# A Mamba and local-attention kernel: packed step products, query sums on GpSimd, and another way in for group 1

## The edit

- The rank product of a group (256 to 16) is computed in four parts, each half of the tokens and half of the 256 inputs, into four blocks of 32 output partitions. The step product (16 to 256) takes its two token halves from the two halves of the partitions; it also sums the two input halves.
- The token shift of a group before the feed-forward part takes three products over all tiles of the group, where there were two or three per tile.
- POOL adds the sine part and multiplies by the norm for queries and keys together (1024 columns), in place. PE transposes the result once. The exponential has no scale any more, and its bias is the row maximum itself, so the step exp_bias is gone.
- Group 1 uses the A banks for its first four products in place of Y, and these steps, and its convolution, stand among group 0's states in the orders. u, gate and delta have two buffers each; hu and th are gone, their values are kept in u and delta.
- Masks and rotary tables are prepared later (inside the DVE order), and the transfers of weights are issued in another order, more of them by SP. Two memsets move from DVE to POOL. ACT loads two function tables by hand at the start.
- All five orders are written anew.

```diff
+EARLY = (1,)
...
 def banks_of(step, args):
+    if step in ("u_in", "gate_in", "rank", "step_in"):
+        return "A" if args[0] in EARLY else ""
     banks = HOLDS.get(step, "")
     return "Y" if banks == "B" and args[0] in LATE else banks
...
-        dt1_w = sb("dt1_w", [P, HALF, RANK])
-        dt2_w = sb("dt2_w", [RANK + 1, DI])
+        dt1_w = sb("dt1_w", [P, HALF, PART])
+        dt2_w = sb("dt2_w", [P, DI])
...
-        hu = sb("hu", [P, HALF * SEQS, SEQ])
-        th = sb("th", [P, HALF * SEQS, SEQ])
-        gate = sb("gate", [P, HALF * SEQS, SEQ])
-        u = sb("u", [P, HALF * SEQS, SEQP])
+        gate = sb("gate", [P, 2, HALF * SEQS, SEQ])
+        u = sb("u", [P, 2, HALF * SEQS, SEQP])
         du = sb("du", [P, HALF * SEQS, SEQP])
-        delta = sb("delta", [P, HALF * SEQS, SEQ])
-        dt1_s = sb("dt1_s", [RANK + 1, TOK])
+        delta = sb("delta", [P, 2, HALF * SEQS, SEQ])
+        dt1_s = sb("dt1_s", [P, TOK // 2])
...
+            pool.memset(qkT[:, :, :, 0:WIN], 0.0)
+            pool.memset(v_even[:, :, :], 0.0).then_inc(zeros_late, 1)
...
-            def exp_bias(q):
-                if q >= 2:
-                    pool.wait_ge(prob_sb, 2 * (q - 1))
-                pool.wait_ge(rn_sb, q + 1)
-                pool.wait_ge(max_sb, q + 1)
-                pool.tensor_tensor(nbias[:, q % 2, :], nmax[:, q % 2, :], rn[:, q % 2, 0:HEADS], ALU.mult).then_inc(nmax_sb, 1)
-
             def rotate(q):
                 pool.wait_ge(rope_mul, 2 * q + 2)
-                if q:
-                    pool.wait_ge(qkT_ps, 2 * q)
-                pool.tensor_tensor(kr[:, :], qkc[:, q % 2, 1, :], qks[:, q % 2, 1, :], ALU.add).then_inc(rope_add, 1)
+                both_qk = qkc[:, q % 2].rearrange("p a x -> p (a x)")
+                pool.tensor_tensor(both_qk, both_qk, qks[:, q % 2].rearrange("p a x -> p (a x)"), ALU.add).then_inc(rope_add, 1)
                 pool.wait_ge(rope_add, q + 1)
                 pool.wait_ge(rn_sb, q + 1)
-                pool.tensor_tensor(heads(kr[:, :]), heads(kr[:, :]),
-                                   rn[:, q % 2, HEADS:].unsqueeze(2).to_broadcast((P, HEADS, DH)),
+                all_heads = heads(both_qk)
+                pool.tensor_tensor(all_heads, all_heads, rn[:, q % 2, :].unsqueeze(2).to_broadcast((P, 2 * HEADS, DH)),
                                    ALU.mult).then_inc(qk_sb, 1)
...
-                    act.wait_ge(y_ps, 2 * HALF * g)
-                act.activation(u[:, both(g), 1:], hu[:, both(g), :], ACT.Silu).then_inc(u_sb, 1)
+                act.activation(u[:, g % 2, both(g), 1:], u[:, g % 2, both(g), 1:], ACT.Silu).then_inc(u_sb, 1)
             def silu_gate(g):
-                if g:
-                    act.wait_ge(mo_ps, g)
...
+                act.wait_ge(d1_ps, 2 * HALF * (g + 1))
+                act.activation(dt1_s[:, 0:n], entry(g)[0][:, 0:n], ACT.Identity, bias=col("dt1_b")).then_inc(d1_sb, 1)
             def softplus(g):
                 load_table(EXP_AND_LN)
-                if g:
-                    act.wait_ge(delta_sb, g)
-                for h in range(HALF):
-                    act.wait_ge(z_ps, HALF * g + h + 1)
-                    act.activation(th[:, ab(g, h), :], seqs(bk(Y[h], g)), ACT.Abs).then_inc(za_sb, 1)
-                act.wait_ge(za_sb, HALF * g + HALF)
-                act.activation(th[:, both(g), :], th[:, both(g), :], ACT.Exp, scale=-1.0).then_inc(e_sb, 1)
+                if g >= 2:
+                    act.wait_ge(scan_sb, NST * (g - 1))
+                act.wait_ge(z_ps, 2 * HALF * (g + 1))
+                act.activation(by_half(delta[:, g % 2, both(g), :]), z_of(g), ACT.Abs).then_inc(za_sb, 1)
+                act.wait_ge(za_sb, g + 1)
+                act.activation(delta[:, g % 2, both(g), :], delta[:, g % 2, both(g), :], ACT.Exp, scale=-1.0).then_inc(e_sb, 1)
                 act.wait_ge(e_sb, g + 1)
-                act.activation(th[:, both(g), :], th[:, both(g), :], ACT.Ln, bias=1.0).then_inc(l_sb, 1)
+                act.activation(delta[:, g % 2, both(g), :], delta[:, g % 2, both(g), :], ACT.Ln, bias=1.0).then_inc(l_sb, 1)
             def decays(g, n):
...
                         h = 2 * c + a
                         ins = act.activation(prob[:, h, :], bank_of(q, a)[:, c * P:(c + 1) * P], ACT.Exp,
-                                             bias=nbias[:, q % 2, h:h + 1], scale=rn[:, q % 2, h:h + 1],
+                                             bias=nmax[:, q % 2, h:h + 1],
                                              accum_out=den[:, q % 2, h:h + 1])
                     ins.then_inc(prob_sb, 1)
...
-            steps = {"conv0": lambda g: g and convolve(g, 0), "conv1": lambda g: g and convolve(g, 1), "differences": differences,
+            coefficients()
+            dve.wait_ge(w_cols, 16)
             convolve(0, 0)
             convolve(0, 1)
-            coefficients()
-            masks()
-            rotation_tables()
+            state_weights()
...
                 pe.wait_ge(xT_in, g * 16 + 16)
-                if g:
-                    pe.wait_ge(yg_sb, HALF * g)
-                for h in (1, 0):
-                    if h == 0 and g:
-                        pe.wait_ge(m_sum, g)
-                    ins = mm(bk(Y[h], g), in_w[:, h * P:(h + 1) * P], bk(xT_s, g))
-                ins.then_inc(u_ps, HALF)
+                free("u_in", g)
+                if g and g not in EARLY:
+                    pe.wait_ge(m_sum, g)
+                for h in range(HALF):
+                    mm(bk(entry(g)[h], g), in_w[:, h * P:(h + 1) * P], bk(xT_s, g)).then_inc(u_ps, 1)
...
-                    ins = mm(Y[0][0:RANK, 0:tok_of(g)], dt1_w[:, h, :], u[:, ab(g, h), 1:], h == 0, h == HALF - 1)
-                ins.then_inc(d1_ps, 1)
+                free("rank", g)
+                if g not in EARLY:
+                    pe.wait_ge(gate_sb, HALF * g + 1)
+                n = tok_of(g) // 2
+                for k in range(2):
+                    for h in range(HALF):
+                        lo = (2 * k + h) * PART
+                        if SIZES[g] == 2:
+                            rhs = u[:, g % 2, h * SIZES[g] + k, 1:]
+                        else:
+                            rhs = u[:, g % 2, h, 1 + k * n:1 + (k + 1) * n]
+                        mm(entry(g)[0][lo:lo + PART, 0:n], dt1_w[:, h, :], rhs).then_inc(d1_ps, 1)
             def step_in(g):
                 pe.wait_ge(d1_sb, g + 1)
-                pe.wait_ge(gate_sb, HALF * (g + 1))
+                free("step_in", g)
+                if g not in EARLY:
+                    pe.wait_ge(gate_sb, HALF * (g + 1))
+                n = tok_of(g) // 2
                 for h in range(HALF):
-                    mm(bk(Y[h], g), dt2_w[:, h * P:(h + 1) * P], bk(dt1_s, g)).then_inc(z_ps, 1)
+                    for k in range(2):
+                        mm(entry(g)[k][:, h * n:(h + 1) * n], dt2_w[half(k), h * P:(h + 1) * P], dt1_s[half(k), 0:n]).then_inc(z_ps, 1)
             def skip(g):
                 if g == 0:
                     pe.wait_ge(diag_done, 1)
                 pe.wait_ge(delta_sb, g + 1)
+                if g:
+                    pe.wait_ge(m_sum, g)
...
@@ -1400,21 +1420,14 @@
                 if q == LATE[0]:
                     pe.wait_ge(m_sum, GROUPS)
                 free("qk_T", q)
-                pe.wait_ge(rope_mul, 2 * q + 2)
-                for part in range(2):
+                pe.wait_ge(qk_sb, q + 1)
+                for a in range(2):
                     for c in range(PAIRS):
                         for w in range(2):
-                            pe.matmul(bank_of(q, w)[:, c * WIN:(c + 1) * WIN], (qkc, qks)[part][half(w), q % 2, 0, c * P:(c + 1) * P],
-                                      ident[half(w), half(w)], start=part == 0 and c == 0, stop=part == 1,
-                                      is_transpose=True, skip_group_check=True)
-                pe.wait_ge(qk_sb, q + 1)
-                for c in range(PAIRS):
-                    for w in range(2):
-                        ins = pe.matmul(bank_of(q, w)[:, (PAIRS + c) * WIN:(PAIRS + c + 1) * WIN],
-                                        kr[half(w), c * P:(c + 1) * P], ident[half(w), half(w)], start=False, stop=True,
-                                        is_transpose=True, skip_group_check=True)
-                        if c == PAIRS - 1:
-                            ins.then_inc(qkT_ps, 1)
+                            ins = pe.transpose(bank_of(q, w)[:, (a * PAIRS + c) * WIN:(a * PAIRS + c + 1) * WIN],
+                                               qkc[half(w), q % 2, a, c * P:(c + 1) * P], ident[half(w), half(w)])
+                            if a and c == PAIRS - 1:
+                                ins.then_inc(qkT_ps, 1)
...
-                for i in range(tiles_of(g)):
-                    lo, mid, hi = i * D, i * D + D // 2, (i + 1) * D
-                    mm(M[:, lo:mid], ident[:, :], x2[:, i, 0:D // 2])
```

(100 more changed lines are left out.)

554 lines of the change are left out of this document (262 added, 292 removed).

## What the kernel has to compute

```python
u = silu(conv4(x @ in_w + in_b))                                # 256 wide, per channel, causal
delta = softplus((u @ dt1_w + dt1_b) @ dt2_w + dt2_b)           # rank 16
A_bar = exp(delta[..., None] * A)                               # 16 states
h[t] = A_bar[t] * h[t-1] + (A_bar[t] - 1) / A * B_mat.T * u[t]
y = (einsum("bldn,nd->bld", h, C_mat) + D_vec * u) * silu(x @ gate_w + gate_b)
x = layernorm(x + y @ out_w + out_b)
for l in range(2):                                              # DIM 128, 8 heads of 64, window 64
    q, k, v = split(shift_token(x) @ wqkv[l])                   # shift_token: upper 64 channels one token later
    q, k = l2norm(q) * q_scale[l], l2norm(k) * k_scale[l]
    q, k = rotary_xpos(q, k)                                    # q*cos*scale + rotate_half(q)*sin*scale
    x = x + local_attention(q, k, v) @ wo[l]                    # own window and the one before, softmax
    a, g = split(layernorm(shift_token(x)) @ w1[l] + b1[l])
    x = x + (a * gelu(g)) @ w2[l] + b2[l]
x = layernorm(x)
```

## The kernel as it stood

| | before |
|---|---|
| time, median of 3 | 1107.11 us |
| profiled execution: its time / its span | 1106.03 / 1103.8 us |
| PE busy | 967.1 us (88%) |
| PE weight load busy | 593.9 us (54%) |
| DVE busy | 863.2 us (78%) |
| ACT busy | 832.3 us (75%) |
| POOL busy | 671.5 us (61%) |
| chain that ended last, by engine | PE 47%, ACT 18%, issue 13%, DVE 11%, POOL 11% |
| POOL power for the norms, L761, x64 | 212.5 us, 3321 ns each |
| POOL power for the softmax, L767, x64 | 126.5 us, 1976 ns each |
| POOL add and multiply of the keys, L780 and L783, x64 each | 84.7 and 77.5 us |
| POOL bias of the exponentials, L774, x64 | 21.3 us, 332 ns each |
| mean granted TensorE clock | 0.967 of full |

### Its profile

How to read it: one execution, slowest core, us unless ns; L and a number is a source line. 1 busy time by engine, 2 the same in 40 slices (tenths; PEclk the granted TensorE clock), 3 DMA queues, 4 the chain that set the end, 5 groups by cost and what they waited for, 6 DMA issues and landing times.

```text
span 1103.8 us, 27452 instructions
## 1 busy us (share of the span) xinstructions
PE 967.1 (88%) x10784; PEld 593.9 (54%) x10784; DVE 863.2 (78%) x1184; ACT 832.3 (75%) x1909; POOL 671.5 (61%) x513
## 2 busy tenths in 40 slices
PE   4677779799999899999999999998999999996775
PEld 1222345456555465557465646465665766665463
DVE  7776897898888877998799878996988875642543
ACT  4455777886998669886988699877879887783570
POOL 2004764688578666876567857685656777661561
PEclk9988899899999999999999999999999999998897
DMA  6000100000000100000000110010001011010010
GB/s 217 10 15 1 26 1 15 14 18 15 16 16 17 39 20 16 21 16 19 22 17 16 35 26 15 12 40 10 21 7 30 16 25 26 7 25 6 14 32 10
DMA packets 22354, 25.59 MB, mean 23 GB/s; under 512 B 2710, under 2 KB 14545, under 8 KB 22225
## 3 DMA queue, kind: packets, MB, share of 16 engines
q1 hardware_dynamic: 20783, 22.49, 7.9%
q10 hardware_dynamic: 1442, 1.34, 0.4%
HBM read 9.13 MB, written 2.10 MB: 10 GB/s over the span
## 4 chain that ended last, share of the span: by engine, by line
PE 47%; ACT 18%; issue 13%; DVE 11%; POOL 11%; ACTq 1%; POOLq 0%; DVEq 0%
PE M L1257 11%; PE YY L1257 10%; ACT prob L926 8%; PE AA L1257 8%; PE C L1257 6%; DVE scan L1073 4%; PE BB L1257 4%; POOL rn L761 4%; PE BB L1407 2%; PE BB L1395 2%; POOL rden L767 2%; PE C L1458 1%; ACT qkT L914 1%; ACT probT L895 1%; POOL kr L780 1%
## 5 line engine op out<-in xcount | busy, mean ns | idle before, releaser
L1073 DVE TENSOR_TENSOR_SCAN scan<-du,decay 128x1028 f32<-128x1028 f32 (+1 forms) x160 | 297.4, 1898 | 8.7 <-PE YY L1257 4.9
L926 ACT ACTIVATE prob<-BB,nbias,rn 128x128 f32<-128x128 f32 x472 | 208.7, 464 | 48.0 <-POOL nbias L774 47.3
L761 POOL TENSOR_TENSOR rn<-ssc,expo 128x16 f32<-128x16 f32 x64 | 212.5, 3321 | 19.8 <-ACT prob L926 15.1
L871 ACT ACTIVATE decay<-delta,negA 128x1024 f32<-128x1024 f32 (+1 forms) x160 | 153.3, 985 | 16.6 <-DVE scan L1073 12.1
L767 POOL TENSOR_TENSOR rden<-den,minus 128x8 f32<-128x8 f32 x64 | 126.5, 1976 | 49.5 <-ACT prob L926 49.5
L1257 PE MATMUL YY<-scan,diag 64*64 64x512 f32 (+1 forms) x1280 | 142.7, 538 | 15.3 <-DVE scan L1073 15.2
L1257 PE MATMUL AA<-wqkv,hT 128*128 128x512 f32 x256 | 131.4, 638 | 11.8 <-DVE qks L1148 10.2
L756 POOL TENSOR_SCALAR ssc<-ss 128x16 f32<-128x16 f32 x64 | 47.7, 745 | 91.1 <-DVE ss L1130 90.2
L1130 DVE TENSOR_REDUCE ss<-sq 128x16 f32<-128x1024 f32 x64 | 77.3, 1208 | 29.4 <-ACT sq L889 29.3
L926 ACT ACTIVATION_READ_ACCUMULATOR prob<-BB,nbias,rn 128x1 f32 x472 | 99.8, 211 | 0.0
L1162 DVE TENSOR_REDUCE nmax<-BB 128x8 f32<-128x1024 f32 x59 | 71.9, 1218 | 31.8 <-PE BB L1257 31.6
(11 more groups left out here) (158 smaller groups left out, 2062.4 us busy)
## 6 DMA issues: line engine op xcount, KB each, us to landing
v_even<-v_odd SPq DMA_DIRECT2D x96, 128.0 KB, 2.3
x<-in_x SPq DMA_DIRECT2D x6, 256.0 KB, 3.8
wqkv<-in_wqkv SPq DMA_DIRECT2D x1, 1536.0 KB
xT<-in_xT SPq DMA_DIRECT2D x6, 256.0 KB, 3.8
out<-outb SPq DMA_DIRECT2D x6, 256.0 KB, 2.6
w<-in_w SPq DMA_DIRECT2D x1, 682.0 KB
xT<-in_xT SPq DMA_DIRECT2D x4, 128.0 KB, 2.6
x<-in_x SPq DMA_DIRECT2D x4, 128.0 KB, 4.4
```

What stands on the lines that cost most here:

```text
L761: pool.tensor_tensor(rn[:, q % 2, :], ssc[:, :], expo[:, 0:2 * HEADS], ALU.pow).then_inc(rn_sb, 1)
L871: act.activation(decay[:, at % A_RING, both(g), 1:], delta[:, both(g), :], ACT.Exp, scale=negA[:, n:n + 1]).then_inc(decay_sb, 1)
L926: ins = act.activation(prob[:, h, :], bank_of(q, a)[:, c * P:(c + 1) * P], ACT.Exp, bias=nbias[:, q % 2, h:h + 1], scale=rn[:, q % 2, h:h ...
L1073: dve.tensor_tensor_scan(state, step, a, 0.0, ALU.add, ALU.mult).then_inc(scan_sb, 1)
```

## On the chip

The kernel now needs 3.0% less time.

The changed kernel took 1073.9 us (median of 4 runs, 1072.02 to 1078.18) and the kernel before, run beside it, 1107.61 us (median of 4, 1102.87 to 1111.83). The ratio is 0.9702, with a 95% interval of 0.9653 to 0.9751: by the ratio 33 us, or 3%, faster.

A forecast was written before the change was run, and what follows sets the result against it. The prediction took PE's program order to bound the middle and serial waits the start. From 1107 us it took 18 for the opening and 30 for PE, added 15 for POOL: 1074 us, range 1050 to 1101.

The forecast's parts named there:

- PE's program order sets the pace in the middle: Middle 300 us: PE, busy 284.89 us against POOL's 215.95, was said to set the pace through its program order.
- Packed products 12 us and grouped shift 4 us: On PE: packing rank and step products was to save 12 us together, grouping the token shift 4 us.
- The queries' transposes 14 us: On PE: dropping eight transposes of the queries' sine part, 25.2 us overlapped busy time, was to save 14 us.
- POOL gives back 15 us: POOL's larger add and multiply, which the queries' transposes await, were to return half of PE's gain, 15 us.
- The hop over POOL ahead of the softmax, worth little: Between row maximum and softmax: the step over POOL goes, claimed worth little, with no size given.
- The opening 18 us: At the start: clearing the way to the first scan and moving group 1's work under group 0 save 18 us together.
- the part about masks and tables: Ahead of the first scan: masks and tables leave the way, taking off about 5 us.
- Group 1's early entry: Group 1's convolution, gate and step size move under group 0's scans; the 21.6 us between groups shrinks to perhaps 8.

## Review

### Why the prediction was right about the time and wrong about where it comes from

The main cause of the 33 us: PE and ACT, which both hold up the tiles, were relieved together. On PE it is the shorter products: with the packed step products and the grouped token shift both undone, the changed kernel took 1103.33 us, 29.4 us more. On ACT it is the softmax's exponential without its scale operand (382 ns in place of 464): with a scale column of ones put back, and nothing else changed, the kernel took 1101.26 us, 27.4 us more. (These are differences of medians from different rounds; by the ratios to the kernel before in the same round they are 31 and 26 us.) Either one missing takes away most of the gain, and the two losses together, 57 us, are more than the whole, so they are no terms of a sum. In the kernel before, with its longer products and old orders, taking out the scale operand is worth 10.5 us (1093.56 against 1104.05 us).

Why the two losses overlap is not shown. One reading is that the two engines take turns in setting the pace, so that a relief of one counts in full only with the other. The other is that the orders, written anew for the shorter instructions, lose when any length in them is changed back. No run has both losses at once, or the new forms in the old orders.

Point by point:

- **PE's program order sets the pace in the middle.** Half right. PE was busy 95% there, and every part given back to it cost time. But ACT, busy 85% of the same stretch, held up the tiles as well: 10.5 us went with the scale operand alone. The forecast read the share of PE and did not ask which exponential changes its form.
- **The scale operand.** This is the step that failed: it had no term. The norm was followed to POOL, where it costs, and not away from ACT, where it frees 82 ns of every exponential. The two forms can be told apart ahead of time only by their operands: on the page of before, L926 reads nbias and rn. The Trainium skill, "ScalarE: Activation LUTs", section "What ACT_TABLE_LOAD costs", states that each per-partition pointer operand adds about 93 ns to an activation; the traces come near it with 82 to 86 ns (464 or 465 with the scale column, 382 or 378 without). As an estimate by that page, 93 ns by 512 exponentials are 48 us of ACT's time; with the column put back, ACT's busy time rose by 44 us.
- **Packed products 12 us and grouped shift 4 us.** Mis-sized, the shift above all: about 17 and 12 us measured (15 and 15 by the ratios). The forecast gave the shift 4 us without a reason, though its groups held 62.0 us of overlapped busy time in the trace of the kernel before. Its columns stay the same; but ten products of 64 columns follow one another every 0.22 us, each recorded as two, with two loads of 128 weight columns (192 ns each, overlapped), while three long ones take 1.35 us in all. The Trainium skill, "TensorE: Matmul & The Clock Gate", section "LDWEIGHTS (loading the stationary operand)", puts a load at its number of columns divided by 1.2, in ns, 107 for 128 columns. Half of the measured 0.22 us, one of the two loads recorded for each product, agrees with it.
- **The queries' transposes 14 us.** Somewhat too much: with the transposes back on PE the kernel took 9.9 us more than with the queries' sine part left out altogether (neither applies the queries' norm).
- **POOL gives back 15 us.** Wrong, though its load was foreseen well (259.71 us busy of the middle 300, forecast 257). With the queries' part of POOL's work left out the time fell by 3 us, to 1070.83 us, within the intervals. POOL had 24% of the chain with that work and 6% without. As for the wait, PE's transposes stood idle behind POOL's product for 2.2 us in all in the changed kernel.
- **The hop over POOL ahead of the softmax, worth little.** Not tested. ACT's idle time ahead of the exponentials fell from 48.0 to 34.0 us; it was 45.0 us with the hop and without the scale, and 32.9 us the other way round, so it goes with the hop.
- **The opening 18 us.** Wrong: 5 us at the first attention tile. The first scan did come 6.2 us sooner (24.24 to 18.00 us), the part about masks and tables. Group 1's early entry brought nothing that can be measured: undone, the kernel took 1075.62 us. Its input arrived too late, PE waited 4.69 us for it in the midst of group 0, and group 0 ended 5.4 us later than before (gate step at 43.13 and 48.50 us), although it had begun sooner. With the packed products and the grouped shift undone the first attention tile came at 122.1 us, so that some 4 of the 5 us look like a part of the products' 29.4, and not a gain beside it; one profile of each shows it.

So the time of 1074 us was met by luck. The forecast took about 13 us too much for the opening and 4 for the transposes, gave back 12 us too much by POOL, took 13 us too little for PE's products, and nothing for ACT. These errors do not cancel by themselves: with the measured values in the places of its terms (5, 9.9, 29.4 and 27.4 us off, 3 us back) its sum would be a gain of 69 us and a time of 1038 us, and with the 10.5 us that the scale operand is worth in the kernel before, 52 and 1055 us. Measured were 33 us. The values overlap, and what the new orders are worth by themselves, gain or loss, was not measured; that the scale operand counts for 27.4 us in them and for 10.5 us in the old ones may lie in the orders as much as in PE's relief, and stays open.

### What to carry to other kernels

When a factor moves from one engine to another, list the operands of the instruction that it leaves, not only of the one that it joins: here one operand was 82 ns of 464, 512 times. Undoing parts one by one can give losses that sum to more than the gain, here 57 us against 33; so a loss measured in the changed kernel is no term of its gain. An engine's share of the chain is not the price of its work: POOL had 24%, and taking out its added work gave 3 us. Before a step is moved forward in a fixed order, check when its input transfer lands; here PE stood 4.69 us for it, with everything behind it in its order.
